# A graph layer on one core: how the count matmul of each edge tile is oriented

## The chip, the cores and the metric

One core of a Trainium2 chip runs the kernel. The metric is the device time of the whole program in microseconds (us), smaller is better. The engines are named as the profile names them: PE is TensorE's matmul stream and PEld its loads of stationary operands, DVE is VectorE, ACT is ScalarE, POOL is GpSimd, SP is SyncE.

## The reference

A graph of 3125 nodes with 128 features each and 100000 edges, sorted by their target node. An edge has one of 16 types, a node one of 8. Each target node takes the mean over its incoming edges of a type, transformed by that type's 128 x 128 matrix, and adds the means of all types.

```python
def _L0_gnn_ref(feats, W_edge, b_edge, W_node, b_node, src, dst, ntypes, etypes):
    hW = jnp.einsum('nd,tdf->tnf', feats, W_edge) + b_edge[:, None, :]
    msg = hW[etypes, src]
    seg = dst * T + etypes
    counts = jax.ops.segment_sum(jnp.ones(msg.shape[0], dtype=msg.dtype), seg, num_segments=N * T)
    msg = msg / counts[seg][:, None]
    agg = jax.ops.segment_sum(msg, dst, num_segments=N)
    hN = jnp.einsum('nd,tdf->tnf', feats, W_node) + b_node[:, None, :]
    out = hN[ntypes, jnp.arange(N)] + agg
    return jax.nn.relu(out)
h = jnp.maximum(_layernorm(x, axis=-1), 0.0)
x = x + _L0_gnn_ref(h, L0_gnn_W_edge, L0_gnn_b_edge, L0_gnn_W_node, L0_gnn_b_node, src, dst, node_type_8, edge_type_16)
```

What matters here are the counts: how many edges of each type each target node has.

## The kernel before

The kernel adds up the rows of h for each pair of target node and edge type, and only then multiplies the sums by the type's matrix. It works in **tiles** of 128 edges, 782 of them (NT), and in **blocks** of 128 target nodes, 25 of them (NB); a block has about 32 tiles (STEP). Since the edges are sorted, a tile's targets lie in a window of 7 nodes, which with 16 types gives 112 columns (WIN). For each tile VectorE writes a one-hot matrix of 128 edges by 112 columns (`make_onehot`, 12 tiles ahead, in a ring of 24).

The rows of a tile come in one of two ways. For six tiles in seven GpSimd gathers them from a table in HBM with one indirect DMA each (674 in all, in a ring of 24 slots; after each four it waits for `s_tile`, which the count matmul of a tile raises). For each seventh tile, 108 in all, TensorE picks them: VectorE makes selection matrices (`pick`), 25 gather matmuls add into the PSUM tile p_gather, spread over seven slots, and ScalarE copies the result out to rows_pe (`rows_out`), after which the next gather may start.

The order of work is written out by hand. Every engine runs the same loop over tiles s = 0 to 781, and what it does at s is a **slot**; within each engine the work stays in program order. In a slot TensorE first runs `tile(s)`, three matmuls with the one-hot as moving operand that add the rows into a PSUM bank, at an offset read from a register that `load_offsets` refills each eight tiles; then three or four gather matmuls; then the parts of older blocks (`part_of_block`, called with u, the slot counted from the block's first tile); and last `tile_counts(s)`. ScalarE and VectorE move finished banks to `sums` (`copy_bank`, `add_bank`). For a block, slots u = 32 to 35 hold its node matmuls, 48 to 63 one product a slot of a type's sums with its matrix, and one slot behind each product VectorE scales it by the count and adds it to `part` (`scaled`).

`tile_counts` has the one-hot as moving operand, 112 columns, and as stationary operand a slice of one_col, a matrix that is zero but for one column of ones. The slice puts the tile's column sums into row u of p_count, and a group of 32 tiles adds up into the same PSUM region, one row each:

```python
nc.tensor.matmul(p_count[:, 0:WIN], lhsT=one_col[:, P - 1 - u:2 * P - 1 - u], rhs=onehot[:, t % ONEHOTS],
                 start=t == first_of_group(c), stop=t == end_of_group(c) - 1).then_inc(s_tile, 1)
```

When a group is full, ScalarE copies its 32 rows to counts_T (`counts_out`). Then seven matmuls with `place` bring the counts to the block's 128 nodes (`counts`, slot 40), VectorE makes the reciprocals (`count_use`, 41), TensorE transposes the counts (`counts_turned`, 42), VectorE turns them into a 0/1 matrix (`present`, 43), and `bias` (45) adds the biases of the types that occur to p_even. ScalarE copies that to `base` (`base_out`, 47) before the first product may overwrite p_even. The last blocks have their own slots: with DONE = 38, the last block but one runs these steps one slot after the other from tile 775, and its products, four a slot, from tile 778. The last block runs them behind the loop.

## Time and profile before

| | us |
|---|---|
| median of three runs (lowest, highest) | 919.81 (919.30, 921.61) |
| the profiled execution, its own time | 919.21 |
| its span, first to last instruction | 917.5 |

The mean granted TensorE clock of the profiled execution is 0.996 of full speed. All times inside are counted from the span's start. The program has a start of about 50 us (normalising x, writing the table, preparing indices), then the loop over 782 tiles until 904 us, then the last block. Busy time of PE isn't time at its peak, as matmuls are pipelined and their ends are modelled; what a matmul costs the stream is read from its start to the next start, or from the chain of waits, which gives a step only the time until the next step begins.

### The profile page before, as it was taken

What the parts mean: (1) busy time and instruction counts of PE and PEld (TensorE: products, weight loads), DVE (VectorE), ACT (ScalarE), POOL (GpSimd) and SP (SyncE); (2) the same over time, 40 slices, a digit from 0 to 9 for tenths busy, and PEclk for the clock granted to TensorE, in tenths of its full rate; (3) what the DMA queues carried; (4) which work ended last, traced back from release to release, by engine and by line L of the source; (5) the groups of instructions that cost most, each with busy time, mean ns of one, the idle gap of its engine ahead of it and who ended that gap; (6) DMA issues with size and microseconds to landing.
All of it is one profiled execution on the core that took longest, in us unless ns stands there. A gap on an engine that the chain in (4) does not pass through costs nothing.

```text
span 917.5 us, 22733 instructions
## 1 busy us (share of the span) xinstructions
PE 837.2 (91%) x7458; PEld 630.9 (69%) x7458; DVE 680.9 (74%) x2760; ACT 162.6 (18%) x364; POOL 653.4 (71%) x698
## 2 busy tenths in 40 slices
PE   0599999999999999999999999999999999999986
PEld 0366767777777767677677677777677676777776
DVE  6877768778778778677687687787787776877656
ACT  3411111111111111111111111111111121121111
POOL 2577777777777777777777777777777677777770
PEclk9999999999999999999999999999999999999999
DMA  9433333333333333333333333333333333332230
GB/s 269 132 90 89 88 90 90 91 92 90 89 93 90 89 93 87 91 94 88 90 90 90 92 90 88 90 87 86 90 87 86 86 88 90 86 91 79 77 79 24
DMA packets 62131, 84.88 MB, mean 93 GB/s; under 512 B 13217, under 2 KB 50594, under 8 KB 61890
## 3 DMA queue, kind: packets, MB, share of 16 engines
q0 software_dynamic: 32352, 66.30, 27.8%
q1 hardware_dynamic: 15266, 9.99, 3.7%
q10 hardware_dynamic: 14400, 7.08, 2.9%
q8 instruction: 71, 1.16, 0.5%
q14 instruction: 42, 0.34, 0.1%
HBM read 79.32 MB, written 4.00 MB: 91 GB/s over the span
## 4 chain that ended last, share of the span: by engine, by line
PE 80%; DVE 10%; ACT 5%; issue 3%; DMA 1%; ACTq 0%; DVEq 0%; SPq 0%
PE p_gather L1050 45%; PE acc L1034 13%; PE p_even L1063 5%; PE p_even L1107 4%; ACT rows_pe L585 4%; PE p_odd L1107 4%; PE p_count L1041 3%; PE acc L1010 3%; DVE part L842 2%; DVE picks L762 2%; ACT sums L576 1%; DVE hT_m L786 1%; DMA x_sb<-in_x 1%; DVE onehot L753 1%; PE p_even L1085 1%
## 5 line engine op out<-in xcount | busy, mean ns | idle before, releaser
L457 POOL DMA_INDIRECT rows<-h_table,src_T x674 | 641.2, 951 | 222.9 <-issue 189.3
L1050 PE MATMUL p_gather<-h,picks 128*128 128x384 bf16 x2700 | 568.9, 329 | 19.4 <-ACT rows_pe L585 14.6
L762 DVE TENSOR_SCALAR picks<-src_h,pick_id 128x384 bf16<-128x384 f16 x900 | 350.2, 405 | 10.3 <-PE p_gather L1050 10.0
L1050 PEld LDWEIGHTS p_gather<-h,picks 128*128 128x128 bf16 x2700 | 237.6, 102 | 114.6 <-ACT rows_pe L585 21.2
L1034 PE MATMUL acc<-onehot,rows 128*128 128x112 bf16 x2022 | 230.0, 229 | 4.2 <-issue 2.6
L753 DVE TENSOR_SCALAR onehot<-iota_w,rel_T 128x112 bf16<-128x112 bf16 x782 | 204.1, 265 | 1.1 <-DVE rel_T L744 0.7
L1034 PEld LDWEIGHTS acc<-onehot,rows 128*128 128x128 bf16 x2022 | 141.7, 101 | 38.6 <-issue 13.2
L1041 PE MATMUL p_count<-onehot,one_col 128*128 128x112 bf16 x782 | 166.3, 213 | 0.2 <-ACT counts_T L592 0.2
L773 DVE TENSOR_TENSOR sums<-sums,acc 128x112 f32<-128x112 f32 x124 | 33.5, 270 | 165.2 <-ACT sums L576 150.1
L585 ACT ACTIVATE rows_pe<-p_gather 128x384 bf16<-128x384 f32 x108 | 52.9, 490 | 398.0 <-PE p_gather L1050 398.0
L576 ACT ACTIVATE sums<-acc 128x400 f32<-128x400 f32 (+3 forms) x125 | 62.3, 499 | 262.7 <-PE p_count L1041 262.7
L1041 PEld LDWEIGHTS p_count<-onehot,one_col 128*128 128x128 bf16 x782 | 77.9, 100 | 16.1 <-ACT counts_T L592 0.4
L1107 PEld LDWEIGHTS p_even<-w_e,sums 128*128 128x128 f32 x392 | 67.9, 193 | 15.7 <-DVE part L842 3.3
L1107 PE MATMUL p_even<-w_e,sums 128*128 128x128 f32 x392 | 75.9, 280 | 2.4 <-DVE part L842 1.9
L1107 PEld LDWEIGHTS p_odd<-w_e,sums 128*128 128x128 f32 x392 | 67.3, 191 | 14.9 <-DVE part L842 2.7
L1107 PE MATMUL p_odd<-w_e,sums 128*128 128x128 f32 x392 | 75.2, 277 | 1.9 <-DVE part L842 1.6
L1063 PEld LDWEIGHTS p_even<-w_n,hT_m 128*128 128x128 f32 x384 | 53.9, 191 | 20.2 <-issue 15.5
L1063 PE MATMUL p_even<-w_n,hT_m 128*128 128x128 f32 x384 | 60.2, 279 | 8.2 <-DVE part L842 7.8
L842 DVE SCALAR_TENSOR_TENSOR part<-p_even,rcnt,part 128x128 f32<-128x128 f32 x171 | 58.6, 346 | 7.4 <-PE p_even L1107 6.7
L842 DVE SCALAR_TENSOR_TENSOR part<-p_odd,rcnt,part 128x128 f32<-128x128 f32 x173 | 59.1, 346 | 6.6 <-PE p_odd L1107 5.2
L786 DVE SCALAR_TENSOR_TENSOR hT_m<-nty_row,hT 128x128 f32<-128x128 int32 x200 | 56.3, 284 | 0.0
L1010 PE MATMUL acc<-zeros 128*128 128x512 bf16 x125 | 47.6, 386 | 1.5 <-issue 1.3
(125 smaller groups left out, 324.4 us busy)
## 6 DMA issues: line engine op xcount, KB each, us to landing
rows<-h_table,src_T POOLq DMA_INDIRECT x674
src_b<-in_src ACTq DMA_DIRECT2D x36, 192.0 KB
nty_row<-in_node_type SPq DMA_DIRECT2D x1, 1562.5 KB
out<-outb SPq DMA_DIRECT2D x24, 64.0 KB, 1.8
h_table<-h SPq DMA_DIRECT2D x2, 672.0 KB
x_sb<-in_x SPq DMA_DIRECT2D x2, 448.0 KB, 6.9
h_table<-h SPq DMA_DIRECT2D x1, 576.0 KB
w_n<-in_L_gnn_W_node SPq DMA_DIRECT2D x1, 512.0 KB
```

The source lines that it names most:

```text
L457: return nc.gpsimd.indirect_dma_start(rows[:, slot].rearrange("p k d -> p (k d)"), None, table, bass.IndirectOffsetOnAxis(ap=idx, axis=0))
L576: last = nc.scalar.activation(sums[:, :, a:a + n], acc[:, k % BANKS, :, WIN_NODES:WIN_NODES + n], ACT.Copy)
L585: nc.scalar.activation(rows_pe[:, i % ROWS_PE], p_rows.rearrange("p (k d) -> p k d", k=3), ACT.Copy).then_inc(s_rows, 1)
L753: nc.vector.tensor_scalar(onehot[:, t % ONEHOTS], iota_w[:], rel_T[:, t:t + 1], None, ALU.is_equal).then_inc(s_onehot, 1)
L762: nc.vector.tensor_scalar(picks[:, g % 2, j].rearrange("p (q e) -> p q e", q=PICK_GROUP), src_h[:, g % 2, :, 0:P], pick_id[:, j:j + 1], No ...
L842: nc.vector.scalar_tensor_tensor(part[:, t % 2], of, rcnt[:, t:t + 1], onto, ALU.mult, ALU.add).then_inc(s_part, 1)
L1010: nc.tensor.matmul(acc_bank(k % BANKS), lhsT=zeros[:, 0:P], rhs=zeros[:], start=True, stop=False, skip_group_check=True)
L1034: nc.tensor.matmul(w, lhsT=of[:, k], rhs=hot, start=False, stop=False, skip_group_check=True)
L1041: nc.tensor.matmul(p_count[:, 0:WIN], lhsT=one_col[:, P - 1 - u:2 * P - 1 - u], rhs=onehot[:, t % ONEHOTS], start=t == first_of_group(c), ...
L1050: last = nc.tensor.matmul(p_rows, lhsT=picks[:, g % 2, j, q * P:(q + 1) * P], rhs=h3[:, j].rearrange("p k d -> p (k d)"), start=j == 0, st ...
L1063: last = nc.tensor.matmul(out_of(b), lhsT=hT_m[:, t], rhs=w_n[:, t], start=t == 0, stop=False)
L1107: nc.tensor.matmul(product_of(b, t), lhsT=sums[:, t, col:col + P], rhs=w_e[:, t], start=True, stop=True).then_inc(s_prod, 1)
```

## The change

A tile's counts become one column in place of one row. The one-hot is now the stationary operand, padded to 128 columns whose last 16 are zero, and the moving operand is a single column of ones: the result is a column of 112 sums, written to column u of p_count. Each tile has a column of its own, so nothing is added up in PSUM. When a group is full, ScalarE copies its 32 columns to `cols` (`columns_out`). One matmul a block, with `cols` as stationary operand and 112 columns of a bf16 identity as moving operand, turns them into rows, in a free part of p_odd (`columns_turned`, slot 39); ScalarE copies these to counts_T (`counts_out`), and from there the steps are as before. They shift: `counts`, `count_use`, `counts_turned`, `present` and `bias` go to slots 41, 42, 43, 44 and 46, and by one slot in the last block but one, while the products stay where they were.

```diff
@@ -138,7 +138,7 @@
-        onehot = sb("onehot", [P, ONEHOTS, WIN], BF16)
+        onehot = sb("onehot", [P, ONEHOTS, P], BF16)
...
-        one_col = sb("one_col", [P, 2 * P - 1], BF16)
+        ident_b = sb("ident_b", [P, P], BF16)
+        cols = sb("cols", [P, P], BF16)
...
-            nc.gpsimd.memset(one_col[:], 0.0)
+            nc.gpsimd.memset(ident_b[:], 1.0)
+            nc.gpsimd.memset(onehot[:, :, WIN:P], 0.0)
...
-            nc.gpsimd.memset(one_col[:, P - 1:P], 1.0).then_inc(s_const, 1)
+            nc.gpsimd.affine_select(out=ident_b[:], in_=ident_b[:], compare_op=ALU.is_equal, fill=0.0, base=0,
+                                    pattern=[[-1, P]], channel_multiplier=1).then_inc(s_const, 1)
...
-            def counts_out(c):
+            def columns_out(c):
                 act.wait_ge(s_tile, end_of_group(c))
                 if c >= 1:
+                    act.wait_ge(s_colsT, c)
+                q = row_of_group(c) + first_of_group(c) - (COUNT_OFF + STEP * c)
+                n = end_of_group(c) - first_of_group(c)
+                nc.scalar.activation(cols[:, q:q + n], p_count[:, q:q + n], ACT.Copy).then_inc(s_cols, 1)
+
+            def counts_out(c):
+
+                act.wait_ge(s_colsT, c + 1)
+                if c:
                     act.wait_ge(s_cnt, c)
-                q = row_of_group(c)
-                nc.scalar.activation(counts_T[q:q + STEP], p_count[q:q + STEP, 0:WIN], ACT.Copy).then_inc(s_ct, 1)
+                frm = p_count if c == LAST else p_odd
+                nc.scalar.activation(counts_T[:], frm[:, 2 * P:2 * P + WIN], ACT.Copy).then_inc(s_ct, 1)
...
                         if end_of_group(c) == s:
-                            counts_out(c)
+                            columns_out(c)
+                            if c == LAST:
+                                counts_out(c)
+                    b, r = divmod(s - (COUNT_OFF + STEP + 2), STEP)
+                    if r == 0 and 0 <= b < LAST - 1:
+                        counts_out(b)
+                    if s == STEP * (LAST - 1) + DONE + 1:
+                        counts_out(LAST - 1)
...
-            nc.vector.memset(counts_T[:], 0.0)
+            nc.vector.memset(cols[:], 0.0)
...
-                nc.vector.tensor_scalar(onehot[:, t % ONEHOTS], iota_w[:], rel_T[:, t:t + 1], None,
+                nc.vector.tensor_scalar(onehot[:, t % ONEHOTS, 0:WIN], iota_w[:], rel_T[:, t:t + 1], None,
...
                 if b == LAST - 1:
-                    if u == DONE + 1:
+                    if u == DONE + 2:
                         count_use(b)
-                    if u == DONE + 2:
+                    if u == DONE + 3:
                         present(b)
...
-                if u == 41:
+                if u == COUNT_OFF + STEP + 4:
                     count_use(b)
-                if u == 43:
+                if u == COUNT_OFF + STEP + 6:
                     present(b)
...
-                hot = onehot[:, t % ONEHOTS]
+                hot = onehot[:, t % ONEHOTS, 0:WIN]
...
                 if t == first_of_group(c) and c >= 0:
-                    pe.wait_ge(s_ct, c + 1)
-                nc.tensor.matmul(p_count[:, 0:WIN], lhsT=one_col[:, P - 1 - u:2 * P - 1 - u], rhs=onehot[:, t % ONEHOTS],
-                                 start=t == first_of_group(c), stop=t == end_of_group(c) - 1).then_inc(s_tile, 1)
+                    pe.wait_ge(s_cols, c + 1)
+                nc.tensor.matmul(p_count[:, u:u + 1], lhsT=onehot[:, t % ONEHOTS], rhs=ones[:, 0:1],
+                                 start=True, stop=True).then_inc(s_tile, 1)
+
+            def columns_turned(c):
+
+                pe.wait_ge(s_cols, c + 2)
+                if c != LAST:
+                    pe.wait_ge(s_part, T * c + 1)
+                to = p_count if c == LAST else p_odd
+                nc.tensor.matmul(to[:, 2 * P:2 * P + WIN], lhsT=cols[:], rhs=ident_b[:, 0:WIN], start=True, stop=True).then_inc(s_colsT, 1)
...
             def counts(b):
-                pe.wait_ge(s_ct, b + 2)
+                pe.wait_ge(s_ct, b + 1)
...
                 if b == LAST - 1:
                     if u == DONE + 1:
+                        columns_turned(b)
+                    if u == DONE + 2:
                         counts(b)
-                    if u == DONE + 2:
+                    if u == DONE + 3:
                         counts_turned(b)
-                    if u == DONE + 3:
+                    if u == DONE + 4:
                         bias(b)
...
-                if u == 40:
+                if u == COUNT_OFF + STEP + 1:
+                    columns_turned(b)
+                if u == COUNT_OFF + STEP + 3:
                     counts(b)
-                if u == 42:
+                if u == COUNT_OFF + STEP + 5:
                     counts_turned(b)
-                if u == 45:
+                if u == COUNT_OFF + STEP + 8:
                     bias(b)
...
                     tile_counts(s)
+                columns_turned(LAST)
                 counts(LAST)
                 counts_turned(LAST)
```

TensorE's order from the end of slot 39 to the end of slot 40 of the first block. `ISA` reads the register with a tile's offset, the matmuls on acc are the tile's, those on p_gather the gather, TENSOR_LOAD refills the registers. Before:

```order
L1050 MATMUL p_gather<-h,picks 128x384 x4
L1041 MATMUL p_count<-onehot,one_col 128x112
L1018 TENSOR_LOAD off_row
L1034 ISA
L1034 MATMUL acc<-onehot,rows 128x16x7 x3
L1050 MATMUL p_gather<-h,picks 128x384 x4
L1075 MATMUL p_odd<-counts_T,place 128x16 x7
```

And of the changed kernel:

```order
L1079 MATMUL p_gather<-h,picks 128x384 x4
L1071 MATMUL p_odd<-ident_b,cols 128x112
L1062 MATMUL p_count<-ones,onehot 128x1
L1039 TENSOR_LOAD off_row
L1055 ISA
L1055 MATMUL acc<-onehot,rows 128x16x7 x3
L1079 MATMUL p_gather<-h,picks 128x384 x4
```

The count stands where it stood with one moving column, the turning matmul L1071 is new in slot 39, and the seven matmuls with place have left slot 40 for the next one.

TensorE's order in tiles 776 to 778, where the last block but one is brought to its products. Matmuls on acc from w_n and hT_m are the last block's node matmuls, L1081 is counts_turned, L1085 bias. Before:

```order
L1081 MATMUL p_odd<-ident,cnt_sb 128x128
L1041 MATMUL p_count<-onehot,one_col 128x112
L1034 ISA
L1034 MATMUL acc<-onehot,rows 128x16x7 x3
L1063 MATMUL acc<-w_n,hT_m 128x128 x4
L1085 MATMUL p_even<-bias_r,bias_l 128x128
```

And of the changed kernel, where L1110 is counts_turned, L1114 bias and L1136 the products:

```order
L1092 MATMUL acc<-w_n,hT_m 128x128 x4
L1110 MATMUL p_odd<-ident,cnt_sb 128x128
L1062 MATMUL p_count<-ones,onehot 128x1
L1055 ISA
L1055 MATMUL acc<-onehot,rows 128x16x7 x3
L1114 MATMUL p_even<-bias_r,bias_l 128x128
L1136 MATMUL p_even<-w_e,sums 128x128 x4
```

The transposed counts have moved behind the node matmuls, and the bias stands right ahead of the products.

ScalarE's order at the end of the program, from the last block but one: base is base_out, sums are bank copies. Before:

```order
L592 ACTIVATE counts_T<-p_count 32x112
L576 ACTIVATE sums<-acc 128x16x15
L578 ACTIVATE sums<-acc 128x16x10
L598 ACTIVATE base<-p_even 128x128
L576 ACTIVATE sums<-acc 128x16x25
L592 ACTIVATE counts_T<-p_count 32x112
L576 ACTIVATE sums<-acc 128x16x25
L598 ACTIVATE base<-acc 128x128
```

And of the changed kernel:

```order
L598 ACTIVATE cols<-p_count 128x32
L606 ACTIVATE counts_T<-p_odd 128x112
L581 ACTIVATE sums<-acc 128x16x15
L583 ACTIVATE sums<-acc 128x16x10
L612 ACTIVATE base<-p_even 128x128
L581 ACTIVATE sums<-acc 128x16x25
L598 ACTIVATE cols<-p_count 128x8
L606 ACTIVATE counts_T<-p_count 128x112
L581 ACTIVATE sums<-acc 128x16x25
L612 ACTIVATE base<-acc 128x128
```

Where one copy stood there are two, and the second waits for the turning matmul between them; the bank copies follow behind both.

## Rows read from the trace of the kernel before

**Rows 1.** The page: busy us of each engine, share of the span, instructions.
```profile
PE 837.2 (91%) x7458; PEld 630.9 (69%) x7458; DVE 680.9 (74%) x2760; ACT 162.6 (18%) x364; POOL 653.4 (71%) x698
```

**Rows 2.** The chain that ended last, its shares of the span by line.
```profile
by line: PE p_gather L1050 45.3%; PE acc L1034 13.0%; PE p_even L1063 5.2%; PE p_even L1107 4.0%; ACT rows_pe L585 3.7%; PE p_odd L1107 3.7%; PE p_count L1041 3.5%; issue 3.5%; PE acc L1010 2.8%; DVE part L842 2.4%; DVE picks L762 2.4%; ACT
```

**Rows 3.** Timeline, TensorE, 397 to 404: start us, us, engine, line, what, count, idle before.
```profile
397.18 0.21 PE L1041 MATMUL p_count<-onehot,one_col 128*128 128x112 bf16 x1
397.23 0.35 PE L1034 MATMUL acc<-onehot,rows 128*128 128x112 bf16 x3
...
398.12 0.21 PE L1041 MATMUL p_count<-onehot,one_col 128*128 128x112 bf16 x1
...
401.48 0.21 PE L1041 MATMUL p_count<-onehot,one_col 128*128 128x112 bf16 x1
...
403.16 0.57 PE L1063 MATMUL p_even<-w_n,hT_m 128*128 128x128 f32 x3 [0.45 <-DVE part L842]
```

**Rows 4.** Line L1050, the gather: what ended TensorE's idle time, us, times.
```profile
  ACT rows_pe L585: 35.8, 103
```

**Rows 5.** Line L1034, a tile's matmuls: loads (ns min/median/max); what ended idle time.
```profile
L1034 PEld LDWEIGHTS acc<-onehot,rows x2022: 95/98/110, 52.6 to 903.1; 128*128 128x128 bf16 x184
...
  issue: 23.0, 73
```

**Rows 6.** Line L1063, the node matmuls: what ended TensorE's idle time.
```profile
  DVE part L842: 7.8, 15
```

**Rows 7.** Line L1107, the products: what ended TensorE's idle time.
```profile
  DVE part L842: 9.6, 15
```

**Rows 8.** GpSimd's gathers: the page (busy us, mean ns, idle), then its waits for counts.
```profile
L457 POOL DMA_INDIRECT rows<-h_table,src_T x674 | 641.2, 951 | 222.9 <-issue 189.3
...
  PE p_count L1041: 33.6, 83
```

**Rows 9.** The chain in order of time near the end: start us, us, what.
```profile
894.50 0.05 PE p_count L1041
...
894.72 0.05 PE p_count L1041
...
895.95 0.19 PE p_odd L1075 x7
...
897.51 0.11 PE p_odd L1081
...
898.80 0.24 PE p_even L1085 x2
...
899.06 0.28 ACT base L598
```

**Rows 10.** Timeline, VectorE: first and last row of a stretch, no idle time between.
```profile
394.95 0.27 DVE L773 TENSOR_TENSOR sums<-sums,acc 128x112 f32<-128x112 f32 x1 [1.83 <-ACT sums L576]
...
402.67 0.35 DVE L842 SCALAR_TENSOR_TENSOR part<-p_odd,rcnt,part 128x128 f32<-128x128 f32 x1
```

**Rows 11.** Timeline of the last block's counts, TensorE, ScalarE and VectorE.
```profile
903.07 0.35 PE L1034 MATMUL acc<-onehot,rows 128*128 128x112 bf16 x3
...
904.45 0.25 ACT L592 ACTIVATE counts_T<-p_count 32x112 bf16<-32x112 f32 x1 [0.67 <-PE p_count L1041]
...
906.21 0.17 DVE L808 TENSOR_SCALAR cnt<-p_gather 128x16 f32<-128x16 f32 x1
...
906.51 0.33 PE L1081 MATMUL p_gather<-ident,cnt_sb 128*128 128x128 f32 x1 [1.39 <-DVE cnt_sb L809]
...
906.87 0.28 DVE L822 TENSOR_SCALAR bias_l<-p_gather 16x128 f32<-16x128 f32 x1
```

**Rows 12.** Timeline, GpSimd: the start, the first and the last gather.
```profile
18.90 1.88 POOL L438 TENSOR_TENSOR h<-rem,h 128x896 bf16<-128x896 f32 x1 [14.44 <-ACT h L521]
...
39.28 1.15 POOL L457 DMA_INDIRECT rows<-h_table,src_T  x1 [6.75 <-issue]
...
895.66 1.00 POOL L457 DMA_INDIRECT rows<-h_table,src_T  x1 [0.30 <-issue]
```

More of the change, by code:

```diff
@@ L299, in gnn_program @@
         s_rows = sem("s_rows")
+        s_cols = sem("s_cols")
+        s_colsT = sem("s_colsT")
         s_ct = sem("s_ct")
```

## The prediction

> **What bounds the kernel now.** Begin with the page's busy line [rows 1]: TensorE's matmuls cover 91% of the span, VectorE 74%, GpSimd 71%, ScalarE 18%. Busy time of pipelined matmuls overlaps, so the chain of waits comes second [rows 2]: by its line list 45.3% of the span goes through the gather matmuls (L1050), 13.0% through the matmuls of a tile (L1034) and 3.5% through the count L1041, the matmul that the change rewrites. TensorE's own stream sets the pace, and each count on the chain is worth its full spacing. Third, the timeline of TensorE shows a slot [rows 3]: a count, three tile matmuls, gather matmuls, work of an older block, the next count 0.94 us later. Fourth, what ends TensorE's idle time shows where its stream isn't the bound: ahead of a gather it stands 103 times until ScalarE has copied p_gather out [rows 4], ahead of the tile matmuls 73 times for "issue", its own sequencer [rows 5], and at the node and the product matmuls 15 and 15 times for VectorE's part sums [rows 6, 7]. Last, GpSimd: 674 row gathers of 0.951 us on average, usually 0.30 apart, and 83 times the pause before one ended with a count [rows 8, 12].
>
> **The count itself.** Before, a count moves 112 columns. It starts at 397.18 and the next matmul at 397.23 [rows 3]: 0.05 us, which fits 112 columns at 2.4 GHz, 0.047. Now it moves one column, and its 128 x 128 stationary operand is loaded for that alone. No row shows one column. The bounds are 0.05 (no gain, if the next load sets the spacing) and about 0. The nearest row is L1075, place times counts_T: seven matmuls, each with its own 128 x 128 bf16 stationary operand and only 16 moving columns, and the chain gives the seven 0.19 us [rows 9], 0.027 each. Sixteen columns at 2.4 GHz are 0.007, so it is the load that shows there, and one column can't be much cheaper. I take 0.027: 0.023 saved in each of 782 tiles, 18.0 us if all lay on the path to the end.
>
> **How much of it lies on the path.** From above: 3.5% of 917.5 is 32.1 us, or 642 counts of 0.05 [rows 2]. Shortening steps of the longest chain never gains more than the shortening itself, so 642 x 0.023 = 14.8 is the most by this view. From below, take away the counts that a later wait swallows. One goes at each of the 103 waits for ScalarE: its copy was released by a gather matmul ahead of the count and ends when it did. One goes at each of the 73 sequencer waits. At a wait for VectorE go all counts since VectorE last stood still: in one such stretch it works without a pause from 394.95 to 402.67 [rows 10], TensorE issues six counts meanwhile, the last at 401.48, and then waits 0.45 at the node matmul of 403.16 [rows 3]. Six at each of 15 node waits and two at each of 15 product waits are 120. The 32 tiles after the last gather go too, as there VectorE and ScalarE are waited for in turn. 103 + 73 + 120 + 32 = 328 swallowed, 454 left, 10.4 us. I take 12, between 10.4 and 14.8.
>
> **What is added on TensorE.** One turning matmul a block with 112 columns: 25 x 0.05 = 1.2 us, all of it counted. It waits for ScalarE's copy of the columns, and the next tile's loads and matmuls are queued behind it. Its cover is a whole slot, 0.94 us [rows 3], against a copy of 0.25 [rows 11]: nothing. Without that cover it is some 0.3 a block, 7 us in all.
>
> **What is added on ScalarE.** A second small copy a block, 0.25 to 0.28 us by its nearest rows [rows 9, 11]. It waits for the turning matmul, and the copies of p_gather and of the accumulator banks are queued behind it, for which TensorE and VectorE wait. The turning matmul was issued a slot earlier, and ScalarE is busy for 18% [rows 1]: nothing. In four blocks the copy stands right ahead of a copy of p_gather; should that one come late by it, 4 x 0.28 = 1.1.
>
> **The chain of a block** gets a slot longer: counts, counts_turned and bias move from slots 40, 42 and 45 to 41, 43 and 46, the products stay at 48. So bias to product shrinks from three slots to two, about 2 us, for ScalarE's base copy of 0.28 [rows 9]: nothing.
>
> **The last block but one** has no such room: its products stay at tile 778, and what leads to them is pressed together. Now the counts are transposed at 897.51 and the bias comes at 898.80 [rows 9], with node matmuls between them. After the change the transpose stands where the bias stood, and the bias has to wait for VectorE's present. In the last block the transpose starts at 906.51 and present ends at 907.15 [rows 11], 0.64; with the semaphore 0.7, in which only one tile is left to do. It is on the chain: +0.7.
>
> **The last block** gets a turning matmul and a copy between tile 781 and its counts, about 0.2 + 0.28 and two semaphores, 0.6 us; the last bank's copy is queued behind ScalarE's new wait. Their cover is VectorE, which comes to cnt only at 906.21, after the sums of the block before, while counts_T was ready at 904.70 [rows 11], and the counts take some 0.4. About 1 us of slack: nothing, 0.6 without it.
>
> **The start.** GpSimd makes ident_b and clears the one-hots' last 16 columns instead of making one_col; behind that it stands 14.44 us for ScalarE [rows 12]. VectorE clears cols instead of counts_T. Nothing.
>
> **The sum.** 12.0 gained, 1.2 and 0.7 given back: 10.1 us. The profiled execution took 919.21 (span 917.5), so 909.1. The median of the three runs, 919.81, lies 0.6 above it: 909.7.
>
> **Rivals.** *GpSimd becomes the bound.* At 0.951 + 0.30 = 1.25 us a gather, 673 steps from 39.28 end at 881, so the last starts some 14 us before its 895.66 [rows 8, 12]. TensorE starts the last tile at 903.07 [rows 11], 6.4 after that gather's 1.00 us had ended; a part of this is the landing, which no row shows. So whatever a count costs, the gain stays under 14 + 6.4 = 20, and with 2 us for the landing it is about 18: 901.8. For it: a price near 0 with most counts on the path, 0.045 x 454 = 20. Against it: L1075's seven. Chance 0.12.
>
> *VectorE swallows half.* Masks and part sums fill 16 of a block's 32 slots, and in the stretch of [rows 10] VectorE has no pause. If every count in such slots is lost, 391 remain, of which the waits for ScalarE and the sequencer take half of their 176: 303 x 0.023 = 7.0, less 1.9: 914.7. Against it: the chain has part and picks at 2.4% each [rows 2]. Chance 0.14.
>
> *The change doesn't shorten a count.* The load of the next tile's first stationary operand, 0.098 long [rows 5], no longer hides behind 112 columns, and the spacing stays 0.05. Then 1.9 is added: 921.7. L1075 speaks against it. Chance 0.10.
>
> *Slower: the feed.* The sequencer, not the array, spaces short matmuls. Its place is from a count to the next tile's matmuls, where "issue" ends 73 waits already [rows 5]. At the end of the kernel whole slots of four matmuls follow each other in 0.22, 0.055 a matmul (counts at 894.50 and 894.72 [rows 9]). At 0.055 a count costs 0.005 more, 642 x 0.005 = 3.2, and with 1.9 it is 924.9; from about 0.047 a count upward the change loses. Against it: the seven in 0.19, and that an ordinary slot needs only eight or nine matmuls in 0.94. Chance 0.06. The Trainium skill, TensorE: Matmul & The Clock Gate, section Back-to-back issue gap, speaks against this change in one half of a rule: for 1 to 64 columns the array allows some 25 ns, but where the sequencer decodes matmuls in its own code about 62 ns for each bind. By its 62 the estimate would be 929.4, by its 25 it would be 908.7; L1075's 0.027 [rows 9] agrees with the 25, though only in bursts of seven.
>
> **Chances.** Forecast 0.58, VectorE 0.14, GpSimd 0.12, no shortening 0.10, slower 0.06. Faster by over 0.3% (about what a measurement of this kernel can tell from no change; below 917.0): 0.58 + 0.14 + 0.12 = 0.84. Within 0.3%: 0.10. Slower: 0.06. The range reaches from GpSimd's limit, 902.0, to past VectorE's case with the 1.1 and the 0.6 unpaid, 917.0: it holds 0.84.
>
> **What would show it.** In the profile after: 0.027 from a count's start to the next start, and the count at about 2% of the chain; waits for the copy of p_gather as many and 0.02 longer each; waits of the node matmuls for part 0.1 longer; fewer of GpSimd's 83 waits, its last gather started near 885; in the last block but one 0.7 between transpose and bias. The forecast is wrong if the tile matmul starts 0.05 or more behind the count, or if the turning matmul waits for ScalarE in each block.

## The result and the profile after

The changed kernel takes 907.55 us (median of 4 runs, 907.07 to 908.41), the kernel before 919.55 (4 runs, 919.26 to 921.61): a ratio of 0.9866, with a 95% interval of 0.9849 to 0.9883. It is faster by 12.0 us; the forecast was 909.7, a gain of 10.1. The profiled executions, 919.21 and 907.07, differ by 12.1. Lines have moved: the count is L1062, a tile's matmuls L1055, the gather L1079, the turning matmul L1071, the transpose of the counts L1110, the bias L1114, the products L1136, ScalarE's two small copies L598 (columns) and L606 (turned counts).

First the page's busy line [rows 1], then the chain's shares by line [rows 2]:

```profile
PE 819.4 (91%) x7483; PEld 613.5 (68%) x7483; DVE 680.9 (75%) x2760; ACT 166.7 (18%) x389; POOL 654.8 (72%) x699
```

```profile
by line: PE p_gather L1079 45.4%; PE acc L1055 14.2%; PE p_even L1092 5.3%; PE p_even L1136 4.0%; issue 3.8%; PE p_odd L1136 3.7%; ACT rows_pe L590 3.5%; PE acc L1031 3.0%; DVE part L863 2.6%; DVE picks L783 2.6%; ACT sums L581 1.3%; DVE on
```

The busy lines hardly differ: the shares that a reader sees first say nothing of 12 us. The chain does: the count, 3.5% before, has fallen below the 1.3% of the last share that the line shows. That fall isn't the gain: 3.5% are 32 us, and part of it is booked elsewhere now, as the tile's matmuls behind the count have gone from 13.0% to 14.2%. The timeline of TensorE has the reason [rows 3] (start us, us, what):

```profile
392.45 0.17 PE L1062 MATMUL p_count<-ones,onehot 128*128 128x1 bf16 x1
392.48 0.35 PE L1055 MATMUL acc<-onehot,rows 128*128 128x112 bf16 x3
```

From a count's start to the next start it is 0.03 now; over all 782 counts the median fell from 49 ns to 28. The row's 0.17 runs to a count's modelled end, as the 0.21 did.

The waits that the prediction leant on. First the views by line of the gather and of the tile's matmuls, in which the idle time of TensorE's loads and of its matmuls is added up [rows 4, 5]:

```profile
  ACT rows_pe L590: 39.9, 112
```

```profile
  issue: 21.2, 61
```

Then the waits of the matmuls alone (engine, line, waited for: us, times, longest), of the kernel before and of the changed one:

```profile
PE p_gather L1050 <- ACT rows_pe L585: 14.6, 49, 0.5
PE p_even L1063 <- DVE part L842: 7.8, 15, 1.8
...
PE acc L1034 <- issue: 3.7, 13, 0.6
...
PE acc L1034 <- DVE onehot L753: 1.3, 4, 0.5
```

```profile
PE p_gather L1079 <- ACT rows_pe L590: 17.9, 60, 0.5
PE p_even L1092 <- DVE part L863: 8.4, 16, 1.8
...
PE acc L1055 <- issue: 4.5, 15, 0.4
PE acc L1055 <- DVE onehot L774: 2.4, 7, 0.6
```

The second view leaves out the loads: of the 103 waits for ScalarE of [rows 4] it has 49, of the 73 for "issue" of [rows 5] 13. It doesn't have every stall either, as idle time begins at a matmul's modelled end: a count has a modelled length of 0.17 or 0.21 us, and a shorter wait behind it doesn't show. All four grew: part of what the counts gave was waited out again. How much is told by the starts alone, in the table below.

GpSimd's gathers on the page, its waits for counts, and the last two gathers of its timeline [rows 8, 12]:

```profile
  issue: 189.3, 600
  PE p_count L1062: 22.6, 74
```

```profile
884.17 0.94 POOL L462 DMA_INDIRECT rows<-h_table,src_T  x1 [0.30 <-issue]
885.41 1.01 POOL L462 DMA_INDIRECT rows<-h_table,src_T  x1 [0.31 <-issue]
```

GpSimd's 74 pauses that a count ends are 0.3 us each, the length that its pauses have anyway; before, the longest for a count was 2.4. GpSimd no longer waits for TensorE in earnest, and the last gather starts 10.2 us earlier.

The last block but one, from the chain in order of time, and the last block, from the timeline [rows 9, 11]:

```profile
886.89 0.12 PE p_odd L1110
...
887.04 0.29 DVE bias_l L843
...
887.38 0.50 PE p_even L1114 x2
...
887.90 0.28 ACT base L612
...
888.43 1.13 PE p_even L1136 x8
```

```profile
891.80 0.35 PE L1055 MATMUL acc<-onehot,rows 128*128 128x112 bf16 x3
...
893.39 0.22 PE L1071 MATMUL p_count<-ident_b,cols 128*128 128x112 bf16 x1 [0.30 <-ACT cols L598]
...
893.97 0.36 PE L1104 MATMUL p_gather<-counts_T,place 128*128 128x16 bf16 x7 [0.35 <-ACT counts_T L606]
...
895.25 0.33 PE L1110 MATMUL p_gather<-ident,cnt_sb 128*128 128x128 f32 x1 [0.93 <-DVE cnt_sb L830]
```

The account: the last tile starts at 891.80 instead of 903.07, 11.3 us earlier. That already has what was added: 24 turning matmuls (a median of 49 ns to the next start, 1.2 us) and the tighter end of the last block but one (0.7). So the change in the count gave 13.1 us gross. By the count's own price that would be 625 of the 782 on the path (13.1 / 0.021), but it is made up otherwise. Added up from the traces, from each start to the next, between the first and the last tile (us):

| from ... to | steps | before | after | difference |
|---|---|---|---|---|
| a count to the next tile's first matmul | 781 | 78.8 | 65.0 | -13.9 |
| one matmul of a tile to the next | 1562 | 85.9 | 83.8 | -2.1 |
| a tile's last matmul to a gather matmul | 748 | 80.0 | 82.3 | +2.2 |
| a gather matmul to a node matmul | 92 | 26.3 | 26.9 | +0.6 |

The counts themselves could have given 781 x 0.021 = 16.4. 700 of them are shorter by the whole 0.021; behind most of the others TensorE stands for its sequencer or for a one-hot matrix, and 2.5 us are lost there. Another 2.2 are waited out ahead of the gathers, for ScalarE's copy, and 0.6 ahead of the node matmuls, for VectorE. And 2.1 us come from a tile's own three matmuls, which stand closer together behind a one-column count, some 3 ns a tile; why, no run shows. 16.4 - 2.5 - 2.2 - 0.6 + 2.1 are the 13.1, within rounding.

Another 0.9 came after the last tile; it goes with the granted clock (see the last experiment).

### The profile page after: what moved, and what is told of

Its sections match the earlier page's. It is cut to its first block, busy times and chain, and to the rows that moved or that the text cites. A ratio compares the mean times of both kernels' runs of the same rounds, so it can differ in the third digit from the quotient of the medians.

```text
span 905.3 us, 22857 instructions
## 1 busy us (share of the span) xinstructions
PE 819.4 (91%) x7483; PEld 613.5 (68%) x7483; DVE 680.9 (75%) x2760; ACT 166.7 (18%) x389; POOL 654.8 (72%) x699
## 4 chain that ended last, share of the span: by engine, by line
PE 79%; DVE 11%; ACT 5%; issue 4%; DMA 1%; ACTq 0%; DVEq 0%; SPq 0%
PE p_gather L1079 45%; PE acc L1055 14%; PE p_even L1092 5%; PE p_even L1136 4%; PE p_odd L1136 4%; ACT rows_pe L590 4%; PE acc L1031 3%; DVE part L863 3%; DVE picks L783 3%; ACT sums L581 1%; DVE onehot L774 1%; DVE hT_m L807 1%; DMA x_sb<-in_x 1%; PE p_even L1114 1%; DVE picks L693 1%
## 5 line engine op out<-in xcount | busy, mean ns | idle before, releaser
L462 POOL DMA_INDIRECT rows<-h_table,src_T x674 | 642.2, 953 | 211.9 <-issue 189.3
L1079 PE MATMUL p_gather<-h,picks 128*128 128x384 bf16 x2700 | 569.0, 329 | 21.4 <-ACT rows_pe L590 17.9
L1079 PEld LDWEIGHTS p_gather<-h,picks 128*128 128x128 bf16 x2700 | 237.6, 102 | 117.0 <-ACT rows_pe L590 22.0
L1055 PE MATMUL acc<-onehot,rows 128*128 128x112 bf16 x2022 | 228.2, 228 | 5.9 <-issue 3.6
L774 DVE TENSOR_SCALAR onehot<-iota_w,rel_T 128x112 bf16<-128x112 bf16 x782 | 207.5, 269 | 1.1 <-DVE rel_T L765 0.7
L1055 PEld LDWEIGHTS acc<-onehot,rows 128*128 128x128 bf16 x2022 | 128.4, 100 | 37.9 <-issue 10.9
L1062 PE MATMUL p_count<-ones,onehot 128*128 128x1 bf16 x782 | 130.5, 167 | 0.1
L1062 PEld LDWEIGHTS p_count<-ones,onehot 128*128 128x128 bf16 x782 | 77.7, 99 | 15.9 <-ACT cols L598 0.3
L1136 PEld LDWEIGHTS p_even<-w_e,sums 128*128 128x128 f32 x392 | 66.7, 190 | 16.3 <-DVE part L863 3.4
L1136 PE MATMUL p_even<-w_e,sums 128*128 128x128 f32 x392 | 75.1, 277 | 2.5 <-DVE part L863 1.9
L1136 PEld LDWEIGHTS p_odd<-w_e,sums 128*128 128x128 f32 x392 | 66.8, 190 | 15.3 <-DVE part L863 2.8
L1136 PE MATMUL p_odd<-w_e,sums 128*128 128x128 f32 x392 | 75.1, 277 | 2.0 <-DVE part L863 1.7
```

The source lines that it names most:

```text
L462: return nc.gpsimd.indirect_dma_start(rows[:, slot].rearrange("p k d -> p (k d)"), None, table, bass.IndirectOffsetOnAxis(ap=idx, axis=0))
L774: nc.vector.tensor_scalar(onehot[:, t % ONEHOTS, 0:WIN], iota_w[:], rel_T[:, t:t + 1], None, ALU.is_equal).then_inc(s_onehot, 1)
L1055: nc.tensor.matmul(w, lhsT=of[:, k], rhs=hot, start=False, stop=False, skip_group_check=True)
L1062: nc.tensor.matmul(p_count[:, u:u + 1], lhsT=onehot[:, t % ONEHOTS], rhs=ones[:, 0:1], start=True, stop=True).then_inc(s_tile, 1)
L1079: last = nc.tensor.matmul(p_rows, lhsT=picks[:, g % 2, j, q * P:(q + 1) * P], rhs=h3[:, j].rearrange("p k d -> p (k d)"), start=j == 0, st ...
L1136: nc.tensor.matmul(product_of(b, t), lhsT=sums[:, t, col:col + P], rhs=w_e[:, t], start=True, stop=True).then_inc(s_prod, 1)
```

## Experiments

The edits are given in short, against the changed kernel.

**Is it the moving columns?** Of the changed kernel only the count's width is put back, so that the order, the turning matmul and both copies stay.

```diff
-  nc.tensor.matmul(p_count[:, u:u + 1], lhsT=onehot[:, t % ONEHOTS], rhs=ones[:, 0:1],
+  nc.tensor.matmul(p_count[:, u:u + WIN], lhsT=onehot[:, t % ONEHOTS], rhs=ones[:, 0:WIN],
```

> The changed kernel, but each count moves 112 columns of ones instead of one (the surplus columns are overwritten by later tiles). Theory: the gain is the moving columns alone, 0.021 us in each count that lies on the path, some 625 of 782; so 907.6 + 13.1 = about 920.7, and a count's start to the next start is 0.049 again. Rival: the gain comes from something else in the change (no adding up in PSUM, a one-hot as stationary operand, the granted clock at the end); then it stays within 2 us of 907.6.

Measured: 920.79 us, 1.0017 (1.0007 to 1.0026) of the kernel before, 919.21 beside it. The whole gain is gone, and what is left, 1.6 us, is the price of turning the columns, for which the prediction had 1.2 + 0.7. Chain, shares by line:

```profile
by line: PE p_gather L1081 44.1%; PE acc L1055 14.5%; PE p_even L1094 5.2%; issue 4.0%; PE p_even L1138 3.9%; ACT rows_pe L590 3.7%; DVE picks L783 3.7%; PE p_odd L1138 3.5%; PE p_count L1064 3.4%; DVE part L863 2.6%; DVE onehot L774 1.4%; 
```

The count is back at 3.4%. Start to start, between the first and the last tile, the steps behind the counts take 14.1 us more than in the changed kernel, those within the tiles 2.3 more, those to the gather matmuls 2.2 less: the same three terms, the other way.

**What is the floor of a short matmul?** The count's width runs through 1, 32, 64 and 128 columns, eight tiles each.

```diff
+  w = (1, 32, 64, 128)[t // 8 % 4]
-  nc.tensor.matmul(p_count[:, u:u + 1], lhsT=onehot[:, t % ONEHOTS], rhs=ones[:, 0:1],
+  nc.tensor.matmul(p_count[:, u:u + w], lhsT=onehot[:, t % ONEHOTS], rhs=ones[:, 0:w],
```

> The changed kernel with 1, 32, 64 and 128 moving columns in turn, eight tiles each. Theory: the load of a stationary operand sets a floor of 0.028 us, and above it the columns count at 2.4 GHz: starts 0.028 apart for 1 and for 32 columns, 0.028 to 0.030 for 64, 0.056 for 128. Rival: a fixed price and the columns add up, 0.028, 0.041, 0.054, 0.081.

Measured: 912.6 us, and 28, 28, 28 and 56 ns from a count's start to the next (medians). Two rows with what follows them:

```profile
382.36 0.19 PE L1064 MATMUL p_count<-ones,onehot 128*128 128x64 bf16 x1
382.39 0.34 PE L1055 MATMUL acc<-onehot,rows 128*128 128x112 bf16 x3
...
394.95 0.22 PE L1064 MATMUL p_count<-ones,onehot 128*128 128x128 bf16 x1
395.00 0.35 PE L1055 MATMUL acc<-onehot,rows 128*128 128x112 bf16 x3
```

At 64 columns and fewer nothing more is to be had, and 128 columns at 2.4 GHz are 53 ns. The floor and the columns don't add up: 28 + 53 would be 81. Whether the floor is the load of the 128 x 128 operand, as the theory has it, or a fixed price of each matmul isn't shown: no run varied the load.

**Which counts lie on the path?** One count in seven is made long, 384 columns, 163 ns: 0.135 x 112 = 15.1 us more. In one kernel it is the last count ahead of the gather that waits for ScalarE's copy (PE_EVERY is 7), in the other a count three tiles away.

```diff
+  w = 384 if t % PE_EVERY == 5 else 1     # the other kernel: == 2
```

> The changed kernel, with the count of every seventh tile (the last count ahead of the gather matmuls that wait for ScalarE's copy) moving 384 columns instead of one: by the two levels seen so far (28 ns up to 64 columns, 56 ns at 128) some 0.16 us instead of 0.028, so 0.135 us more in each of 112 tiles, 15.1 us in all. Theory (what a count gains ahead of a wait that is longer than the gain is swallowed by it; the copy is what ends last there, after a mean wait of 0.35 us): the wait shrinks by what the count grew, and the time stays within 907.5 to 910. Rival (the copy itself begins later when the count is later, so that the wait only moves): 919 to 923.

> The same 384 columns, on the count of another seventh tile, three places further from that wait: the same 15.1 us of extra TensorE time. If the waits for ScalarE are behind a transpose that is itself later by the extra time, nothing is swallowed and the time is 919 to 923, less only what waits for the sequencer take (the share that the prediction took for a count's time, some 70 to 82%, would give 918.1 to 919.9). If the waits swallow it wherever it stands, 907.5 to 910. The difference to the kernel with the wide count next to the wait is what the place of a count is worth: by the theory 8 to 14 us.

Measured: 908.41 and 921.04 us on the same chip. (The 0.35 us in the expectation is from the view that adds loads and matmuls; the matmuls' waits are 17.9 us in 60 times.) The first product of the last block but one starts at 888.43 in the changed kernel, at 889.48 (+1.05) with the long count ahead of the wait and at 902.15 (+13.7) with it elsewhere. The gather matmuls' waits for ScalarE, with the long count ahead of the wait and then elsewhere:

```profile
PE p_gather L1081 <- ACT rows_pe L590: 6.9, 27, 0.3
```

```profile
PE p_gather L1081 <- ACT rows_pe L590: 17.4, 58, 0.5
```

With the long count ahead of it this wait gave up 11 of its 17.9 us, and start to start 13.0 (the steps from a tile's last matmul to a gather matmul take 69.2 us instead of 82.3); elsewhere it gave up almost nothing. So of 0.135 us more in a count 7% come through at the one place and 91% at the other. The other five places were not tried. For the change itself the 91% are too high: a wait of 0.02 to 0.13 us swallows a shortening by 0.021 whole and 0.135 only in part. In the kernel with 112 columns everywhere that product starts at 902.34, 13.9 later; without the 2.3 of the tiles' own matmuls that is 11.6 of 782 x 0.021 = 16.4, or 71%.

**What would counts that cost nothing be worth?** The counts are left out but for the first of each group, a tile is told done by its third matmul, and a one-hot buffer comes free one tile later; the counts are wrong by that.

```diff
-  nc.tensor.matmul(p_count[:, u:u + 1], ...).then_inc(s_tile, 1)
+  if t == first_of_group(c): nc.tensor.matmul(p_count[:, u:u + n], ...)
+  last.then_inc(s_tile, 1)                # last: the tile's third matmul
```

> The changed kernel without the count matmuls, but for the first of each group, which fills its columns; the tile's matmuls release what the count released. Its counts are wrong by that. Theory that GpSimd's row gathers are the next bound: their last start comes at best some 3 us earlier than in the changed kernel (882), so the time ends at 901 to 903, with the tiles at the end waiting for their rows. Rival, TensorE's stream goes on being the bound: 625 x 0.028 = 17.5 less, 890.

Measured: 907.23 us, neither number: not 0.4 us better than the changed kernel. TensorE's waits now hold what neither kernel had, and the granted clock falls behind them (waits: us, times, longest; windows: busy us of PE, PEld, DVE, ACT, POOL, then the clock):

```profile
PE acc L1055 <- DMA rows<-h_table,src_T: 16.7, 28, 1.3
```

```profile
840.00:850.00 10.00, 9.21 (x85) 6.53 (x85) 2.69 (x15) 1.75 (x5) 7.56 (x9) 1.00 0.29 79
...
870.00:880.00 10.00, 8.43 (x45) 6.92 (x45) 4.45 (x18) 0.72 (x2) 7.56 (x9) 0.51 0.33 87
```

The last gather starts at 886.12, and between the gathers GpSimd has no wait over 0.3 us. That is GpSimd's own floor, and the changed kernel's 885.41 is at it already.

**The same counts at another place.** All counts stay, but seven at a time go into the wait for ScalarE's copy (fewer at a time only at the end of a group and in the last tiles); a tile is told done by its third matmul, and the column copies and the one-hot buffers wait on a semaphore of their own.

```diff
+  late.append(s)
+  if s % PE_EVERY == PE_EVERY - 1:
+      while late: tile_counts(late.pop(0))
```

> The changed kernel, with the counts taken out of the tiles' order: a tile is told done after its third matmul, and the seven counts of a round go together into the wait for ScalarE's copy (the columns' copies and the one-hot buffers then wait for the counts). 112 rounds x 6 counts x 0.028 us = 18.8 us are moved, of which the waits (0.35 us each, 39.9 us) can take 0.17 us a round. If TensorE's own order is the bound, 907.5 - 18.8 = 889 at the most, but the kernel without counts ended at 907.2, held by GpSimd's gathers: theory (GpSimd's chain from tile 0 to its last gather, 846 us, is the bound as soon as TensorE is a little faster) 905.5 to 908. Rival (without counts TensorE lost the gain only through its lower clock in the pauses, and here, where it has work, it keeps the clock): 895 to 903.

Measured: 908.43 us (907.49 to 909.62), 0.4 above the theory's 908 and far from the rival's 903, with 13.6 us of waits for gathered rows and a mean clock of 0.985.

**GpSimd out of the way.** Three kernels get gathers of 64 rows after the first round of buffers; their sums are wrong by that.

```diff
+  n = P if i < SLOTS else P // 2
-  gather(i % SLOTS, src_T[:, t:t + 1])
+  gather(i % SLOTS, src_T[0:n, t:t + 1], n)
```

> The changed kernel, with GpSimd's gathers of half the rows (64 instead of 128; the sums are wrong by that, the instructions of the other engines stay): GpSimd's pace, 846 us for 673 gathers, falls well under TensorE's. Theory (in the changed kernel TensorE's own order is still the bound, GpSimd sits just beside it: no matmul there waits for gathered rows): 906 to 908. Rival (GpSimd already takes part of the gain in the changed kernel): 895 to 904.

> The kernel without counts (but the first of each group), with the same lighter gathers: results wrong by both. Theory (that kernel ended at 907.2 because GpSimd's gathers, and the lower clock behind TensorE's pauses, took the place of the counts): with GpSimd out of the way the rest of the counts' time, 782 x 0.028 = 21.9 us less what the waits swallow (20 to 40% by the earlier runs), comes off: 889 to 895. Rival (the counts in their present form cost nothing any more, whatever GpSimd does): 905 to 908.

> The kernel that issues seven counts together in the wait for ScalarE's copy, with the lighter gathers. 112 x 0.17 us = 19 us at the most are hidden in these waits, but the waits swallowed part of the counts' time already (a count next to the wait 0.1 of 15.1 us more cost 0.9, one elsewhere 13.5). Theory: with GpSimd out of the way the order is worth 8 to 15 us, 892 to 900. Rival (the seven counts only push the gather matmuls back by what was saved): 906 to 909.

Measured: 907.45, 880.51 and 883.99 us. The changed kernel doesn't notice the lighter gathers: its bound is TensorE's own order. But the two kernels whose counts are gone or moved fall by 26.7 and 24.4 us, more than either theory gave. Groups by line of the changed kernel and of the one with the moved counts, both with light gathers (busy, mean ns, idle before):

```profile
L1080 PE MATMUL p_gather<-h,picks 128*128 128x384 bf16 x2700 | 569.0, 329 | 21.4 <-ACT rows_pe L591 17.7 <-DVE picks L784 0.8 <-issue 0.2
L1056 PE MATMUL acc<-onehot,rows 128*128 128x112 bf16 x2022 | 228.2, 228 | 15.1 <-issue 4.8 <-DVE onehot L775 2.5
...
L1093 PE MATMUL p_even<-w_n,hT_m 128*128 128x128 f32 x384 | 60.2, 279 | 8.6 <-DVE part L864 8.4
```

```profile
L1082 PE MATMUL p_gather<-h,picks 128*128 128x384 bf16 x2700 | 569.1, 328 | 11.5 <-ACT rows_pe L592 7.1 <-issue 0.8
L1057 PE MATMUL acc<-onehot,rows 128*128 128x112 bf16 x2022 | 229.7, 229 | 8.7 <-DVE onehot L776 2.1 <-issue 1.3
...
L1095 PE MATMUL p_even<-w_n,hT_m 128*128 128x128 f32 x384 | 59.9, 278 | 4.4 <-DVE part L865 4.0
```

The gather's idle time fell by 9.9 us: there the counts stand now. What they cost there the starts tell: from a tile's last matmul to the gather matmul behind the wait it is 394 ns in the changed kernel with light gathers, 419 with seven counts in it, and 419 in the kernel without counts too (medians of 107). So in the wait the counts cost nothing, and 782 x 0.028 = 21.9 us have left the rest of the stream, against 107 x 0.025 = 2.7 in longer waits. The node matmuls' idle time fell by 4.2, which the counts don't fill; that a tile is told done earlier, and its buffers come free earlier, would explain it, but was not tried apart. Together that is 23.4 of the 23.5 us between 907.45 and 883.99. (The 880.51 without counts is 3.5 less; 1.1 of it lies in the last block and goes with the clock of the last experiment, the rest was not taken apart.) The tile matmuls' idle time can't be compared: of the 125 matmuls that clear a bank ahead of them these two traces have 7 and 8 on record, and the idle time holds the missing ones (15.1 us here, 5.9 in the full record of the changed kernel). With full gathers none of this is seen, as GpSimd's floor, about 907 us, lies over it.

**The end of the last block but one.** Its counts are copied, turned and added a step earlier, ahead of the node matmuls.

```diff
+  if u == DONE - STEP + 2: counts(LAST - 1)
+  if u == DONE - STEP + 3: counts_turned(LAST - 1)
-  if u == DONE + 2: counts(b)
```

> The changed kernel, with the end of the last block but one in another order: its counts are copied and turned one step earlier, ahead of its nodes' matmuls, so that ScalarE's second copy and VectorE's addition pass beside TensorE's work instead of 0.16 and 0.56 us of waits in the chain. Theory (the turning matmul's extra hop costs 0.66 us there, seen as 1.70 us from that block's transpose to its product against 1.04 before): 0.5 to 0.7 us less, 906.8 to 907.1. Rival (the last block's chain waits for VectorE and ScalarE anyway, so that the saved time is waited out behind it): 907.4 to 907.7.

Measured: 907.51 us (906.78 to 908.72). The theory missed: its time is the rival's, but nothing was saved ahead that could be waited out behind. Chain in order of time:

```profile
886.19 0.07 DVE first_n L817
...
886.28 0.45 DVE place L824
886.74 0.08 DVE cnt L829
886.82 0.09 DVE cnt_sb L830
...
886.95 0.33 PE p_odd L1110
...
888.96 1.13 PE p_even L1136 x8
```

VectorE's queue ends last now: it comes to the block's counts only behind `place`, at 886.74, though they had left TensorE at about 885.4. Transpose to product takes 2.01 us instead of 1.70, and the product starts 0.5 later than in the changed kernel. Moving TensorE's share alone moves the wait.

**The last 0.9 us.** Both kernels once more, as they are; the kernel before took 919.1 us.

> The kernel before, unchanged, for a second profile of its end. In the first the granted clock of TensorE fell to 1.2 GHz from 907.4 to 910.8, in the last block's products, and the stretch from the last transpose to the end took 10.99 us against 10.05 in the changed kernel. If the fall belongs to this kernel's order of work at the end, it is there again, and 0.9 of the 12.2 us between the spans is its; if it is chance, the end may take about 10.05.

> The changed kernel itself once more. Theory of its last 0.9 us (the granted clock in the last block's products is a matter of the single execution): last transpose to end between 10.0 and 11.1 us, the fall of the clock seen in some executions, and the time 907.0 to 908.5. Rival (the change keeps the clock up at the end): 10.05 again with a granted clock of 1.00 in the last products.

Measured for the changed kernel: 907.13 and 909.25 us. The products of the last block, first before (as profiled first), then before again, then after:

```profile
908.78 1.92 PE L1107 MATMUL p_even<-w_e,sums 128*128 128x128 f32 x8
910.49 1.22 PE L1107 MATMUL p_odd<-w_e,sums 128*128 128x128 f32 x8
```

```profile
908.02 1.90 PE L1107 MATMUL p_even<-w_e,sums 128*128 128x128 f32 x8
909.71 1.89 PE L1107 MATMUL p_odd<-w_e,sums 128*128 128x128 f32 x8
```

```profile
896.87 1.06 PE L1136 MATMUL p_even<-w_e,sums 128*128 128x128 f32 x8
897.76 1.06 PE L1136 MATMUL p_odd<-w_e,sums 128*128 128x128 f32 x8
```

After again, they take 1.06 as well. From the last transpose's start to the end of the span it is 10.98 and 10.96 us before, 10.09 and 10.08 after. In the two profiles of before the mean granted clock from 905 to 911 is 0.72 and 0.75, in the two of after it is 1.00 from 894 to 900. So the two profiles of the changed kernel side with the rival. But the kernel with the moved tail, with the same work in the last block, shows 0.83 from 890 to 900 and a product of 1.42, and eight of the 26 executions of the kernel before have a mean clock of 1.000, with a median of 918.72 against 919.19 for the others. All fourteen profiles fall into two kinds: in five that stretch takes 10.07 to 10.10 and the clock holds 1.00 until its last 2 us, in nine it takes 10.91 to 11.20 and the clock falls to about 0.5 on the way (means of 2 us). Among the nine are three that differ from the changed kernel only in the width of counts: 1 to 128 columns in turn, 112 everywhere, and 384 in one of seven away from the wait. So the order of work at the end does not decide it alone. The 0.9 goes with the clock of an execution; whether the shorter stream makes the higher one likelier stays open.

## Why the prediction was right, and where it missed

The forecast's mechanism held: the time lies in its range, nearest to the likeliest case, and the kernel with 112 columns shows that nothing but the moving columns brings the gain. The 2.0 us between the forecast's gain and the profiles' are 1.1 from the gross gain of the counts, which was mis-sized, and 0.9 from the clock at the end, which was not foreseen. Of its signs two missed: the count is not at 2% of the chain but below 1.3%, and the waits of the node matmuls for part did not grow by 0.1 each (7.8 us in 15 before, 8.4 in 16 after).

- **The count, 0.05 to 0.027.** 49 to 28 ns: 0.021 rather than 0.023. L1075 was the right row to price it by, a matmul of few columns with a load of its own, and the rival "the change doesn't shorten a count" falls. That the load sets this price is the prediction's reading and not shown. What no term had are the 2.1 us by which the tiles' own matmuls moved together.
- **How much lies on the path.** 12 us were taken, 522 counts by the prediction's price. Of the counts' own 16.4 us 5.3 were waited out, some 250 counts of 0.021, so that some 530 came through. That 522 meets this is luck in part: it was a value between two bounds, and of the floor's 328 swallowed counts one term is far off. ScalarE's 103 was right: ahead of the gathers 2.2 us were lost, some 105 counts' worth, the median from a tile's last matmul to the gather behind the wait went from 374 to 394 ns, and the long count beside that wait was swallowed to 93%. Behind the count, where 73 were taken for the sequencer, the loss is some 120 counts' worth, with the waits for one-hot matrices in it. The step that failed is VectorE's 120: the node matmuls lost 0.6 us, some 30 counts' worth, and the idle time ahead of the products grew by 0.2 (4.3 to 4.5). That VectorE's waits swallow six counts each was only argued, from one stretch. The 32 counts behind the last gather were not taken apart.
- **What is added on TensorE and ScalarE.** Of all turning matmuls only the last block's found its copy missing, for 0.30 us, and the kernel with 112 columns puts the whole of it at 1.6, against 1.9. The list has 60 waits of the gather matmuls for p_gather's copy instead of 49, 3.3 us more, but by the starts only 2.2 more are spent there, and the count beside the wait accounts for that (108 x 0.021 = 2.3): nothing is left for ScalarE's second copy.
- **The last block but one.** 0.7 was priced between transpose and bias, and 0.65 is there (886.73 to 887.38 by the timeline). From transpose to product it is 1.70 (886.73 to 888.43) instead of 1.04 (898.64 from the bias, which stands where the transpose now does, to 899.68): 0.66.
- **The last block.** Its extra hop was to be hidden by VectorE. TensorE's wait for cnt_sb shrank from 1.39 to 0.93, and the transpose still starts 3.45 us behind the last tile, as before (906.51 - 903.07 = 3.44): nothing, as said.
- **GpSimd as the bound.** Its last gather was put near 885 and came at 885.41. As a rival it was mis-sized. 673 steps of 1.25 from 39.28 gave 881 and a limit of 901.8; the steps are 1.257 on average with no real wait in them ((885.41 - 39.09) / 673), and the difference of 0.007 comes 673 times. The floor lies at 886, and the time above it at 907.2: the range's low end of 902.0 was out of reach for any price of a count. The kernel landed within 0.4 us of a second bound that the prediction had put at 901.8, 5 us lower.
- **VectorE swallows half** falls with the 0.6 us of the node matmuls and the 91%. **The feed** falls with 28 ns, through 782 counts in an ordinary slot and not only in bursts. Of the two halves of the rule of the Trainium skill (TensorE: Matmul & The Clock Gate, section Back-to-back issue gap) the trace agrees with the 25 ns: 711 of the 782 counts are followed after 25 to 29.

## What to carry to other kernels

Which operand of a small product moves is worth looking at: up to 64 columns a matmul with its own load took 28 ns here whatever it moved, at 112 columns 49, at 128 columns 56, and a row of the same kernel that moves few columns gave the price. A shortening counts only where no longer wait follows it at once, so ask of each wait what releases it, and read what was waited out from start to next start: a list of idle times adds up loads, or begins at modelled ends. And before the gain is booked, multiply out the floor of the next engine to its last digit: here a second engine ended 0.4 us behind, and with full gathers neither leaving out the counts nor moving them gave anything more.

## What the runs showed that was not expected

- **Two bounds at one point.** Counts left out, 907.2 us; counts left in with light gathers, 907.45; both, 880.5. Each bound hides the other, and only taking away both shows the 27 us behind them.
- **A gather of half the rows is hardly shorter** on GpSimd (the changed kernel with light gathers):

```profile
L462 POOL DMA_INDIRECT rows<-h_table,src_T x674 | 613.0, 909 | 239.3 <-issue 192.2 <-PE p_count L1063 47.0
```

  909 ns instead of 953; the pauses ahead of them are as long as ever where no count holds them up (211.9 us in all, in the changed kernel and in the one without counts and with light gathers). Yet 44 ns in 674 gathers are 30 us, and the last gather went from 886.12 to 857.93 with the counts left out.
- **Pauses cost clock.** With GpSimd as the bound TensorE stood for gathered rows, up to 1.3 us at a time and 14 times between 850 and 892, and from 850 to 890 the granted clock was between 0.51 and 0.83, part of the time at 1.2 GHz; the same stream with light gathers kept a mean of 0.997. So behind its waits the engine worked more slowly.
